# One graph layer on eight cores: h made one tile at a time in two PSUM banks, the last full block seeded and taken in column halves

## The diff under test

- h is made, split and multiplied one tile at a time, in two PSUM banks instead of four; x is loaded singly up to tile 7, the adjacency in pairs as before. The variance gets its epsilon as three more entries of the spread record, which leaves GpSimd two instructions a tile (power, and mean times scale).
- The first tile's loads are cut by partitions over two queues, and VectorE makes its h and half of its high part.
- The loop counts one tile of ones at every second tile from tile 8 on, eight in all; pieces of 12 and 6 tiles are counted behind the loop.
- The weight is split in single instructions spread over tiles 11 to 22, its load comes one step earlier, and the bias follows it.
- The 32-row block is multiplied and finished after block 0. Block 2 is multiplied in two column halves into banks that hold (x + bias) times 32 already, so its spread is taken from PSUM; its second half is stored from ScalarE's queue.

```diff
+X_LOADS, X_LOAD_OF = spans([1] * 8 + [2] * 9)
+A_LOADS, A_LOAD_OF = spans([1] * 4 + [2] * 11)
+A_STEPS, A_STEP_OF = spans([1] * 4 + [2] * 11)
-COUNTS = {4: (0, 2), 5: (2, 2), 6: (4, 2), 8: (6, 2), 9: (8, 2), 10: (10, 2), 12: (12, 2), 13: (14, 2)}
-LATE_COUNTS = [(16, 10)]
+COUNTS = {8: (0, 1), 10: (1, 1), 12: (2, 1), 14: (3, 1), 16: (4, 1), 18: (5, 1), 20: (6, 1), 22: (7, 1)}
+LATE_COUNTS = [(8, 12), (20, 6)]
+SCALE_STEPS = [11, 14, 17, 20]
-H_RING = 4
-WARM_UP = 16
+H_RING = 2
+WARM_UP = 18
...
+            for t in range(1, T):
+                of = slice(t, t + 1)
+                pool.wait_ge(var_done, t + 1)
+                nc.gpsimd.tensor_tensor(rstd[:, of], mv[:, t, 1:2], minus_half[:], ALU.pow).then_inc(rstd_done, 1)
+                pool.wait_ge(rstd_done, t + 1)
+                nc.gpsimd.tensor_scalar(nmr[:, of], mv[:, t, 0:1], rstd[:, of], -1.0, ALU.mult, ALU.mult
+                                        ).then_inc(stat_done, 1)
...
+            for t in range(1, T):
+                if A_STEPS[A_STEP_OF[t]][0] == t:
+                    adj_high(A_STEP_OF[t])
+                make_h(t)
+                h_high(t)
+                if t in COUNTS:
+                    count_ones(act, COUNTS[t])
...
+            act.wait_ge(bias_added, LAST)
+            act.wait_ge(banks_opened, 1)
+            for cols, product in products[LAST - 1]:
+                ins = nc.scalar.activation(product, x1[:, LAST - 1, cols], ACT.Copy, scale=PRODUCT_SCALE)
+            ins.then_inc(seeded, 1)
...
+            count_ones(act, LATE_COUNTS[0])
+            rectified(0)
+            count_ones(act, LATE_COUNTS[1])
+            rectified(1)
+            rectified(2)
+            store_block(act, 2, HALF_COLS[1], 2)
...
             x_spread(0)
-            x_variances(0)
+            dve.wait_ge(eps_set, 1)
+            x_variance(0)
+            dve.wait_ge(rstd_done, 1)
+            nc.vector.tensor_scalar(first_h[:], x[:, 0, :], mv[:, 0, 0:1], rstd[:, 0:1], ALU.subtract, ALU.mult
+                                    ).then_inc(first_h_made, 1)
+            dve.wait_ge(first_h_made, 1)
+            nc.vector.tensor_scalar(h_hi[:, 0, 0:HALF], first_h[:, 0:HALF], 0.0, None, ALU.max
+                                    ).then_inc(first_high_made, 1)
+            x_spread(1)
+            x_variance(1)
             adj_low(0)
...
+            for t in range(1, T):
+                if t + LEAD < T:
+                    x_spread(t + LEAD)
+                    x_variance(t + LEAD)
+                h_low(t)
+                if t + 1 < T and A_STEPS[A_STEP_OF[t + 1]][0] == t + 1:
+                    adj_low(A_STEP_OF[t + 1])
...
+            dve.wait_ge(product_done[2], 1)
+            nc.vector.bn_stats(block_spread[:, 2, 0:6], products[2][0][1])
+            dve.wait_ge(product_done[2], 2)
+            linked(nc.vector.bn_stats(block_spread[:, 2, 6:12], products[2][1][1]))
+            block_variance(2)
+            add_rows(1)
+            dve.wait_ge(act_counted, len(CHUNKS))
+            nc.vector.tensor_reduce(ones_of_row[:], ones_seen[:], AX.X, ALU.add).then_inc(ones_summed, 1)
+            add_rows(2, 0)
+            add_rows(2, 1)
...
+            for t in range(1, T - 2):
+                pe.wait_ge(a_lo_made, A_STEP_OF[t] + 1)
+                pe.wait_ge(h_hi_made, t + 1)
+                for c in range(C):
+                    times_high(t, c)
+                pe.wait_ge(h_lo_made, t + 1)
+                for c in range(C):
+                    mm = times_low(t, c)
+                mm.then_inc(tile_used, 1)
...
+            pe.wait_ge(seeded, 1)
+            for half in range(2):
+                for k in range(C):
+                    high(2, half, k)
+                for k in range(C):
+                    mm = low(2, half, k)
+                mm.then_inc(product_done[2], 1)
```

More of the change, by code:

```diff
@@ L91, in gnn_kernel @@
                 for b in range(len(BLOCKS)):
[L92 to L95, removed]
+                    engine.wait_ge(stored[b], STORE_COUNTS[b])
+            for cols, product in own["products"][-1]:
+                ins = nc.vector.tensor_scalar(own["x1"][:, len(own["products"]) - 1, cols], product,
+                                              1.0 / PRODUCT_SCALE, None, ALU.mult)
+            ins.then_inc(x1_kept, 1)
             for engine in engines:
-                engine.wait_ge(h2_kept, 1)
+                engine.wait_ge(x1_kept, 1)
             for name in ("x1", "h2"):
@@ L171, in own_rows @@
         h32 = [psum[:, C + k, :] for k in range(H_RING)]
-        flag_acc = psum[0:1, 0, 0:1]
-        h2_acc = own["h2_acc"]
+        products = own["products"]
+        last_product = psum[:, 0, 0:PART_COLS]
+        spread_acc = psum[:, 1, 0:PARTS * 6 + 3]
+        flag_acc = psum[0:1, 2, 0:1]
         LAST = len(BLOCKS) - 1
-        HALF_COLS = [slice(0, D // 2), slice(D // 2, D)]
-        last_product = psum[:, C + LAST, 0:PART_COLS]
-        spread_acc = psum[:, 1, 0:PARTS * 6]
+        HALF_COLS = [slice(0, HALF), slice(HALF, D)]
         def part(q):
             return slice(q * PART_ROWS, (q + 1) * PART_ROWS), slice(q * PART_COLS, (q + 1) * PART_COLS)
[L183 to L187, removed]
+        x_in = [sem(f"x_in{g}") for g in range(len(X_LOADS))]
+        adj_in = [sem(f"adj_in{g}") for g in range(len(A_LOADS))]
         w_in = sem("w_in")
@@ L231, in load_x, with load_adj @@
         def load_x(g):
-            first, n = LOADS[g]
+            first, n = X_LOADS[g]
             nc.sync.dma_start(x[:, first:first + n, :], dram["x_own"][:, first:first + n, :]).then_inc(x_in[g], 16)
[L235 to L238, removed]
-        def sync_loads(sp):
[L241 to L251, removed]
+        def load_adj(g):
+            first, n = A_LOADS[g]
+            nc.sync.dma_start(adjT[:, first:first + n, :], dram["adjT_own"][:, first:first + n, :]
+                              ).then_inc(adj_in[g], 16)
@@ L252, in sync_loads, with x_landed, adj_landed @@
+        def x_landed(engine, t):
+            engine.wait_ge(x_in[X_LOAD_OF[t]], 16 if t > 1 else 32)
+        def adj_landed(engine, g):
+            engine.wait_ge(adj_in[g], 16 if g > 0 else 32)
+        def sync_loads(sp):
+            first_loads(sp, 0)
+            loaded = 2
+            for g, (t, n) in enumerate(A_LOADS[1:], 1):
+                while loaded < len(X_LOADS) and X_LOADS[loaded][0] <= t + n:
+                    load_x(loaded)
+                    loaded += 1
                 load_adj(g)
-                if g + 2 < len(LOADS):
-                    load_x(g + 2)
@@ L263, in sync_loads, with store_block @@
                     [PART_ROWS, PART_COLS])).then_inc(last_in, 16)
+        def store_block(engine, b, cols, after):
+            first, rows = BLOCKS[b]
+            engine.wait_ge(rows_made[b], after)
+            engine.dma_start(dram["out"][first:first + rows, cols], rows_out[0:rows, b, cols]).then_inc(stored[b], 16)
         def sync_stores(sp):
[L266 to L269, removed]
+            store_block(sp, 0, slice(0, D), 1)
+            first, rows = BLOCKS[LAST]
             sp.wait_ge(rows_made[LAST], 1)
@@ L313, in pool_tiles, with block_scale, block_bias @@
             pool.wait_ge(last_in, 16 * 2 * PARTS)
-            nc.gpsimd.tensor_tensor(x1_last[:], x1_last[:], bias_last[:], ALU.add).then_inc(bias_added, 1)
+            nc.gpsimd.tensor_tensor(x1_last[:], x1_last[:], bias_last[:], ALU.add).then_inc(last_bias_added, 1)
         def pool_rows(pool):
[L317 to L325, removed]
+            def block_scale(b):
+                of = slice(T + b, T + b + 1)
+                pool.wait_ge(block_var[b], 1)
+                nc.gpsimd.tensor_tensor(rstd[:, of], mv[:, T + b, 1:2], minus_half[:], ALU.pow).then_inc(block_rstd[b], 1)
+            def block_bias(b):
+                of = slice(T + b, T + b + 1)
+                pool.wait_ge(block_rstd[b], 1)
+                nc.gpsimd.tensor_scalar(nmr[:, of], mv[:, T + b, 0:1], rstd[:, of], -1.0, ALU.mult, ALU.mult
+                                        ).then_inc(block_nmr[b], 1)
+            block_scale(0)
+            block_bias(0)
+            block_scale(LAST)
+            for b in range(1, LAST):
+                block_scale(b)
+                block_bias(b)
         act_counts = [0]
@@ L338, in act_tiles, with ring_free @@
         def act_tiles(act):
[L339 to L354, removed]
-                nc.scalar.activation(h_hi[:, slot:slot + n, :], psum[:, bank:bank + n, :], ACT.Copy
-                                     ).then_inc(h_hi_made, 1)
+            def ring_free(last):
+                if last >= RING:
+                    act.wait_ge(tile_used, last - RING + 1)
             def adj_high(s):
[L359 to L362, removed]
+                t, n = A_STEPS[s]
+                ring_free(t + n - 1)
+                for g in range(A_LOAD_OF[t], A_LOAD_OF[t + n - 1] + 1):
+                    adj_landed(act, g)
                 slot = t % RING
```

(140 more changed lines are left out.)

248 lines of the change are left out of this document (114 added, 134 removed).

## The computation

```python
h = relu(layernorm(x))                       # x: 3327 x 512, float32
x = x + (adj @ (h @ weight) + bias)          # adj: 3327 x 3327
h = relu(layernorm(x))
x = x + aggregate(h)     # softmax attention over the entries where the matrix is exactly 1;
                         # without such an entry every row attends to itself alone, so x + h
```

## Baseline

| | us |
|---|---|
| median of 3 runs (86.8 to 87.92) | 87.87 |
| the profiled execution's own time | 86.87 |
| its span on the slowest core (core 6; the cores have 83.7 to 85.7) | 85.7 |
| TensorE busy in the span | 72.9 (85%) |
| VectorE busy | 62.7 (73%) |
| ScalarE busy | 60.8 (71%) |
| GpSimd busy | 45.3 (53%) |
| mean granted clock of core 6, of full speed | 0.961 |
| granted clock of core 6 from 15 to 25 us | 0.83 |

### Profiler output for the unedited kernel

One profiled execution on the slowest core, in us unless ns is written; L12 is line 12 of the kernel. 1 busy time (PEld: TensorE's weight loads), 2 busy tenths in 40 slices (PEclk: granted clock), 3 DMA queues, 4 the chain that ended last, 5 costly groups with the idle time before them and its releaser, 6 DMA issues.

```text
span 85.7 us, 1630 instructions; the slowest of 8 cores (83.7 to 85.7 us)
## 1 busy us (share of the span) xinstructions
PE 72.9 (85%) x416; PEld 37.2 (43%) x416; DVE 62.7 (73%) x115; ACT 60.8 (71%) x84; POOL 45.3 (53%) x103
## 2 busy tenths in 40 slices
PE   1998889854999999999999999999999999993100
PEld 0332434421455555555555555555555544442100
DVE  3065997899997979999899999735860095588650
ACT  1523586499999999999999959899935299333300
POOL 4625583745823232689798988889920000432510
PEclk9999999998589999999999999999999999999975
DMA  0988999999999999999999600000000000003061
GB/s 3 248 157 236 300 307 306 314 348 342 341 340 328 316 332 325 346 324 332 330 325 161 112 1 0 0 0 4 4 8 8 0 8 0 0 0 122 16 231 47
DMA packets 5717, 14.83 MB, mean 173 GB/s; under 512 B 708, under 2 KB 1860, under 8 KB 5572
## 3 DMA queue, kind: packets, MB, share of 16 engines
q1 hardware_dynamic: 5556, 14.44, 54.9%
q10 hardware_dynamic: 144, 0.21, 0.8%
HBM read 13.80 MB, written 0.85 MB: 171 GB/s over the span
## 4 chain that ended last, share of the span: by engine, by line
PE 65%; DMA 13%; SPq 6%; ACT 4%; DVE 4%; issue 3%; POOL 1%; DVEq 0%; ACTq 0%; POOLq 0%
PE psum L520 19%; PE psum L521 19%; PE psum L524 18%; DMA adjT<-adjT_own 13%; PE psum L560 3%; PE psum L556 3%; PE psum L555 3%; SPq L233 3%; SPq L237 2%; ACT psum L343 2%; ACT h_hi L355 1%; SPq L229 1%; ACT psum L393 1%; DVE bn L490 1%; DVE x_own L474 1%
## 5 line engine op out<-in xcount | busy, mean ns | idle before, releaser
L520 PE MATMUL psum<-a_hi,h_hi 128*128 128x416 f16 x104 | 36.3, 349 | 2.2 <-ACT h_hi L355 1.5
L521 PE MATMUL psum<-a_lo,h_hi 128*128 128x416 f16 x104 | 36.3, 349 | 0.0
L524 PE MATMUL psum<-a_hi,h_lo 128*128 128x416 f16 x104 | 20.7, 339 | 1.3 <-DVE h_lo L432 1.3
L277 POOL TENSOR_SCALAR var_eps<-mv 128x2 f32<-128x2 f32 (+1 forms) x18 | 5.8, 321 | 27.7 <-DVE mv L405 13.6
L399 DVE BATCH_NORM_STATS2 bn<-x 128x6 f32<-128x512 f32 x26 | 16.8, 683 | 4.3 <-DMA x<-x_own 3.9
L343 ACT ACTIVATE psum<-x,nmr,rstd 128x512 f32<-128x512 f32 x25 | 18.5, 770 | 1.4 <-DVE h_lo L432 0.9
L412 DVE SCALAR_TENSOR_TENSOR a_lo<-adjT,a_hi 128x832 f16<-128x832 f32 (+1 forms) x15 | 16.3, 1089 | 2.1 <-ACT a_hi L364 2.0
L432 DVE TENSOR_TENSOR h_lo<-psum,h_hi 128x1024 f16<-128x1024 f32 (+1 forms) x14 | 15.5, 1111 | 2.5 <-ACT h_hi L355 2.5
L520 PEld LDWEIGHTS psum<-a_hi,h_hi 128*128 128x128 f16 x104 | 10.4, 100 | 12.1 <-issue 4.5
L364 ACT ACTIVATE a_hi<-adjT 128x832 f16<-128x832 f32 (+1 forms) x15 | 11.9, 796 | 3.8 <-DMA adjT<-adjT_own 3.8
L524 PEld LDWEIGHTS psum<-a_hi,h_lo 128*128 128x128 f16 x104 | 10.0, 98 | 10.0 <-issue 2.4
(11 more groups left out here) (56 smaller groups left out, 53.6 us busy)
## 6 DMA issues: line engine op xcount, KB each, us to landing
x<-x_own SPq DMA_DIRECT2D x11, 512.0 KB, 15.8
adjT<-adjT_own SPq DMA_DIRECT2D x11, 416.0 KB, 17.5
w_raw<-w SPq DMA_DIRECT2D x1, 1024.0 KB, 19.3
x<-x_own SPq DMA_DIRECT2D x3, 256.0 KB, 6.2
out<-rows_out SPq DMA_DIRECT2D x3, 256.0 KB, 2.6
adjT<-adjT_own SPq DMA_DIRECT2D x3, 208.0 KB, 7.5
x<-x_own SPq DMA_DIRECT2D x2, 128.0 KB, 3.2
bias<-b SPq DMA_DIRECT2D x1, 256.0 KB, 19.8
```

Of the source, the lines that this page charges most:

```text
L520: nc.tensor.matmul(g_acc[c], hi, a_hi[:, t % RING, :], start=(t == 0), stop=False)
L521: nc.tensor.matmul(g_acc[c], hi, a_lo[:, t % RING, :], start=False, stop=False)
L524: return nc.tensor.matmul(g_acc[c], h_lo[:, t % RING, c * P:(c + 1) * P], a_hi[:, t % RING, :], start=False, stop=(t == T - 1))
```

## Forecast, written ahead of the run

The prediction took the loop over 26 tiles as bound by TensorE once filled, with filling the cost. Its terms, 1.9 + 1.1 + 1.0 - 0.3 = 3.7 us saved, gave 84.2 us, range 82.0 to 86.8.

## On the chip

New time over old: 1.0123, so slower.

The changed kernel is slower. Over 20 executions each, taken in turn, it has a median of 87.84 us (87.01 to 88.62) and the kernel before 87.44 us (85.89 to 88.1); the ratio is 1.0123, with a 95% interval of 1.0094 to 1.0152. The ratios in this document leave out slow executions (the cores of one die over 1% longer at a lower clock, or a time over 1.5% above the kernel's fastest), so they can differ from the quotient of the medians.

What follows compares the result with a forecast made beforehand.

Steps and rivals of the forecast that it cites:

- Tile 4 starts 1.9 us earlier: Filling the pipeline: h made tile by tile and an earlier load let tile 4 start at 18.9 us, 1.9 us earlier.
- The half clock goes, counted at 1.1 us: TensorE from tile 4: a shorter gap may spare the half-clock matmuls, worth 1.7 us; two thirds counted, 1.1 us.
- Only 0.3 us are lost in the rest of the loop: Loop: smaller instructions add perhaps 0.2 us a pair on VectorE and ScalarE, mostly covered by TensorE's 4.22; 0.3 us off.
- The tail gains 1.0 us: Behind the last full block: chain of about 4.1 us instead of 5.7, after a product ending 0.6 later; 1.0 us gained.
- The late counts: Tail: the 1.0 us gain would be less where these counts hold ScalarE; no separate size given.
- The rival: Loop: smaller instructions and counts push ScalarE or VectorE above 4.22 us a pair, TensorE stalls, 89 us; no separate chance.
- The start: Loop's first product: hardly moves, because the adjacency's first low half now comes later in VectorE's order; no size given.

## Afterwards

### Why the prediction was wrong

The prediction was 84.2 us, 3.7 us less than before; measured is a ratio of 1.0123 (1.0094 to 1.0152), that is about 1.1 us more. The main cause is a wait for transfers in the middle of the loop, in two places at once. The change put the load of the bias, one 2 KB row sent to all 128 partitions, right behind the weight's in mid-stream, and there the rate fell from some 320 GB/s to 128 to 179 GB/s for about 4 us (two slices of the slowest core's page). And it put GpSimd's first use of the weight at tile 11, where GpSimd, which also makes the scales of h, stood still 2.0 to 4.0 us until the weight had landed. With the bias loaded at the end and the weight's instructions two tiles later the changed kernel took 85.42 us, a ratio to the kernel before of 0.9846 (0.9774 to 0.9918, four executions). The bias at the end alone gave 0.9974, the weight later alone 1.0130; the kernel before, with nothing but its bias moved into mid-stream, came to the same 1.0123. On the slowest cores of the two profiled executions the changed kernel started tile 4 1.3 us earlier, had lost all of that by the first product behind the loop (68.92 against 68.93 us), and lost another 0.4 us in the tail.

Step by step:

- **Tile 4 starts 1.9 us earlier.** Right in kind, and 1.3 us in size: 19.54 us on the slowest core, against 20.83. The smaller instructions ahead of it took what was forecast (0.90, 0.77 and 0.60 us), but ScalarE's start was only 0.5 us earlier, not 0.75.
- **The half clock goes, counted at 1.1 us.** In the profiled execution it did: on none of the eight cores was the granted clock at its low level in the loop. The two cores of before that had the stretch needed 48.10 us from tile 4 to the first product, the others 46.5 to 47.0, so it cost them about 1.5 us; they were its slowest cores. But it is not gone for good. Three variants of the changed kernel (the weight two tiles later, the bias at the end, the first adjacency tile ahead of x's second) had, in the profiled execution of each, a stretch of 3.4 us at half clock on two of eight cores, earlier, from 11.3 to 11.8 us on. Those cores reached tile 4 at 20.5 to 21.3 us, the other cores of the three at 18.8 to 19.8. Those cores alone had a mean granted clock of 0.950 to 0.964 (the others 0.970 or more), and in 7 of the changed kernel's 20 executions the slowest core had 0.959 to 0.964. So the stretch probably came back there too, and how much of the 1.1 us is kept is open.
- **Only 0.3 us are lost in the rest of the loop.** This is the step that failed. From tile 4 to the first product the changed kernel took 49.28 us in the median of its cores, the kernel before 46.65: 2.6 us lost. The step asked only whether the engines' work per pair of tiles fits under TensorE's 4.22 us, and it does: with both waits gone TensorE took 4.22 us a pair on every core, and the stretch 46.77 us. What it did not ask is when GpSimd first needs a transferred tensor, and what had been put into the queue ahead of it. The diff named both: the weight at tile 11 instead of tile 14, and the bias behind the weight.
- **What became of the 2.6 us.** TensorE's gap at 37 us was 0.5 to 1.9 us long, depending on the core, and the slowest core had another of 0.69 us at 42 us, behind adjacency that ScalarE could take only at 39.4 us. The rest came 25 to 30 us later. ScalarE had fallen behind, left the loop at 64.8 us instead of 62.6, and the idle time on its way to the next part of the program (2.05 us) and the table load (1.28 us) were no longer covered: 1.1 us more between the loop's last matmul of two high halves and the first product (2.86 us instead of 1.76).
- **The tail gains 1.0 us.** It lost 0.4: 14.12 us from the first product to the last store, before 13.75. The chain behind the last full block came out as forecast, 4.0 us against 4.1. Mis-sized was where that block's product ends: 10.15 us after the first product, where the kernel before needed 7.9 and the prediction allowed 0.6 more. 0.8 us are the 32-row block ahead of it; about 1.3 us come from TensorE standing in front of the small matmul that joins that block's row parts, with VectorE 0.93 us from having its input. VectorE, too, was busy almost without a break from 75.8 to 80.0 us, so how much a later place for that matmul would return is open; it was not tried.
- **The late counts.** The prediction feared that they hold ScalarE. They did not: ahead of block 1's ReLU it waited 1.49 us for the scale, not the scale for it, and ahead of block 0's they cost at most 0.3 us.
- **The rival** (ScalarE or VectorE above 4.22 us a pair, 89 us) had the right sign and the wrong mechanism. Stalls did come, but they began with waits for transfers (2.0 to 4.0 us for the weight), and the time was 87.8, not 89.

With both waits gone the gain is still well short of 3.7 us: in the median of its cores that kernel reached the first product 1.35 us before the kernel before did (65.79 against 67.14), and its tail was the changed kernel's (14.1 us). The tail is mis-sized by 1.4 us and tile 4 by 0.6.

The start, of which the prediction said that it hardly moves, moved by 1.2 us: the loop's first matmul came at 10.1 us in the median, before at 8.9. The first adjacency tile, now third in both queues and cut in two by partitions, was taken by ScalarE at 8.0 to 9.3 us instead of 4.3 to 5.0. It cost little in the end, since tile 4 is reached sooner all the same, and a run with that tile ahead of x's second took as long (1.0123), because VectorE then waited for x, although ScalarE took the adjacency at 6.1 to 7.3 us. The Trainium skill, "DMA: Bandwidth & Descriptors", section "Rules for kernel authors", advises against two transfers to disjoint halves of the partitions, as they share the same engines, and for one transfer over all 128. The traces do not speak against it: even issued second in its queues, the cut tile was taken at 6.1 to 7.3 us, later than the whole one before; but order and cut were not separated.

### What to carry to other kernels

When a change moves a load or its first use, put both on one time line with the bytes ahead of them before counting instructions: an engine that waits in program order for a tensor needed only later holds up everything it makes for others. Take two waits away together before calling either harmless; here one edit alone brought nothing, the other 1.5 points, both 2.8. And an engine's lead at the end of a loop is worth something: it covers the way into the next stage.

### What the hardware showed that was not expected

- The broadcast load of a 256 KB bias from one 2 KB row slowed all transfers while it ran. In the five kernels with it in mid-stream the rate fell on every core to between 98 and 150 GB/s in its lowest 2 us, somewhere at 30 to 38 us; in the three with it at the end no 2 us between 20 and 40 us were under 287 GB/s. The 1 MB weight, which all eight cores also load, made no such dip. In the lowest 4 us of the dip the 16 transfer engines were busy 0.7 to 1.0 of the time, except on two cores of the kernel before with weight and bias both moved (0.56), so they were for the most part held up, not idle. Why the row is slow to read was not tried; all eight cores do it at about the same time.
- The half-clock stretches of the early loop come on some cores and not on others, and the waits just ahead of them do not tell which. In the kernel before, cores 2 and 6 had one near 21 us behind waits of TensorE of 1.40 and 1.11 us; core 7 had waited 1.57 us there and had none. With the bias at the end, cores 4 and 6 ran about ten matmuls each at half clock, one every 0.35 us, around 12 to 15 us, and tile 4 started there at 20.9 and 20.5 us instead of 19.3.
